# Another merge order of two batch items' steps in the second layer of a cross-attention kernel

### What is the reference?

```python
def _L1_xattn_ref(x, context, xa_mask, qn_w, ..., fc2_b):
    B, N, C = x.shape            # 64, 256, 256
    H = 16; D = C // H; scale = D ** (-0.5)
    xq = layer_norm(x, qn_w, qn_b)
    ctx = layer_norm(context, cn_w, cn_b)
    q = (xq @ q_w).reshape(B, N, H, D)
    kv = (ctx @ kv_w).reshape(B, M, 2, H, D)          # M = 120
    k, v = (kv[:, :, 0], kv[:, :, 1])
    attn = jnp.einsum('bnhd,bmhd->bhnm', q, k) * scale
    attn = jnp.where(xa_mask[:, None, :, :], neg, attn)
    attn = jax.nn.softmax(attn, axis=-1)
    out = jnp.einsum('bhnm,bmhd->bnhd', attn, v).reshape(B, N, C)
    x = x + out @ proj_w + proj_b
    h = layer_norm(x, n2_w, n2_b)
    return x + jax.nn.gelu(h @ fc1_w + fc1_b, approximate=False) @ fc2_w + fc2_b
```

### What was edited?

One list of run lengths is replaced, that of the second layer:

```diff
 RUNS = [
...
-    [0, 2, 1, 1, 1, 1, 3, 1, 1, 3, 1, 1, 5, 1, 5, 1, 3, 2, 1, 2, 1, 1, 1, 1, 6, 1, 1, 1, 1, 2, 1, 1, 1, 3],
+    [0, 1, 1, 3, 1, 1, 1, 2, 2, 1, 1, 1, 1, 2, 1, 1, 3, 1, 5, 1, 5, 2, 1, 1, 1, 1, 7, 1, 1, 2, 1, 1, 1, 3],
 ]
```

### What does the profiler show before the change?

The page is one execution under the profiler, slowest core; times in us unless marked ns, Lnnn a source line. Parts: engine busy times, 40 slices in busy tenths (PEclk is TensorE's granted clock), DMA queues, the critical chain, the costliest instruction groups (busy, mean ns, idle before and its releaser), DMA issues. The chain is left out here.

```text
span 6505.4 us, 135212 instructions
## 1 busy us (share of the span) xinstructions
PE 5621.8 (86%) x44572; PEld 4906.9 (75%) x44572; DVE 3353.5 (52%) x7521; ACT 3706.5 (57%) x6713; POOL 515.2 (8%) x588
## 2 busy tenths in 40 slices
PE   5999999999999999999999778888888888888887
PEld 4777888887877877877777667777777777777776
DVE  5555555555555555555555444444444444444443
ACT  2555555555555555555555346666666666666665
POOL 0000000000000000000000011111101111111110
PEclk7999999999999999999999879988889988899889
DMA  3434444343334444443334222221222111222211
GB/s 68 62 59 64 64 64 61 58 63 60 60 59 64 64 64 60 59 64 59 60 60 64 48 48 45 44 43 40 45 43 45 41 44 42 44 44 44 42 40 33
DMA packets 448904, 346.27 MB, mean 53 GB/s; under 512 B 164528, under 2 KB 447568, under 8 KB 448592
## 3 DMA queue, kind: packets, MB, share of 16 engines
q1 hardware_dynamic: 448592, 341.30, 31.0%
HBM read 59.00 MB, written 33.55 MB: 14 GB/s over the span
## 5 line engine op out<-in xcount | busy, mean ns | idle before, releaser
L811 DVE TENSOR_REDUCE L_neg<-L_ring 128x4 f32<-128x480 f32 (+2 forms) x1792 | 1115.4, 667 | 305.1 <-PE L_ring L979 129.0
L650 ACT ACTIVATE L_probs<-L_ring 120x512 f32<-120x512 f32 (+1 forms) x1792 | 971.5, 598 | 295.9 <-PE L_ring L1016 142.4
L788 DVE TENSOR_TENSOR L_big_lo<-L_split,L_big_hi 128x512 fp32r<-128x512 f32 x512 | 381.8, 746 | 950.6 <-ACT L_split L612 944.2
L629 ACT ACTIVATE L_qs<-L_ring 8x1024 fp32r<-8x1024 f32 x384 | 387.8, 1015 | 704.1 <-PE L_ring L998 695.7
L1013 PE MATMUL L_ring<-L_qs,L_ks 104*120 104x256 f32 (+1 forms) x3072 | 658.1, 316 | 124.5 <-ACT L_qs L629 121.7
L1013 PEld LDWEIGHTS L_ring<-L_qs,L_ks 104*120 104x120 f32 (+1 forms) x3072 | 499.8, 206 | 210.5 <-issue 157.4
L604 ACT ACTIVATE L_big_hi<-L_ring,L_b 128x256 fp32r<-128x256 f32 x1024 | 429.3, 470 | 353.0 <-PE L_ring L894 349.2
L894 PE MATMUL L_ring<-L_ht_hi,L_w_hi 128*128 128x256 f32 x2048 | 603.0, 294 | 4.3 <-DVEq L62 2.9
L894 PE MATMUL L_acc<-L_w_hi,L_big_hi 128*128 128x256 f32 x2048 | 594.4, 290 | 3.0 <-DVE L_big_lo L788 2.7
L894 PE MATMUL L_ring<-L_ht_hi,L_w_lo 128*128 128x256 f32 x2048 | 590.0, 288 | 0.0
L894 PE MATMUL L_ring<-L_ht_lo,L_w_hi 128*128 128x256 f32 x2048 | 589.9, 288 | 0.0
(11 more groups left out here) (197 smaller groups left out, 13515.5 us busy)
## 6 DMA issues: line engine op xcount, KB each, us to landing
L_qs<-L_probs SPq DMA_DIRECT2D x1152, 128.0 KB, 4.2
L_ks<-L_probs SPq DMA_DIRECT2D x384, 128.0 KB, 4.7
L_ks<-L_probs SPq DMA_DIRECT2D x768, 60.0 KB, 2.6
L_xin<-in_x SPq DMA_DIRECT2D x64, 256.0 KB, 3.7
middle<-L_x SPq DMA_DIRECT2D x64, 256.0 KB, 3.6
L_xin<-middle SPq DMA_DIRECT2D x64, 256.0 KB, 2.9
out<-L_x SPq DMA_DIRECT2D x64, 256.0 KB, 2.2
L_cin<-in_ctx SPq DMA_DIRECT2D x128, 120.0 KB, 2.7
```

The lines of the kernel that those rows point to most:

```text
L629: act.activation(v.qs[rows, :, :].rearrange("p (r t) n -> p t r n", t=KT)[:, what[2], :, :], bank_of(v, what)[rows, 0:SEQ].rearrange("p (a ...
L650: act.activation(probs_of(v, (a, g))[0:rows, 512 * n:512 * n + 512], bank_of(v, (*what, n))[0:rows, :], ACT.Exp, scale=DK ** -0.5).then_in ...
L788: last = dve.tensor_tensor(lo, v.full, hi.bitcast(F32), ALU.subtract)
L811: dve.tensor_reduce(out, scores, AX.X, ALU.max, negate=True).then_inc(v.maxed.sem, 1)
```

### How long did it take before?

| | |
|---|---|
| time, median of 3 runs | 6510.93 us (6507.16 to 6512.53) |
| the profiled execution, its own time | 6507.21 us |
| its span in the trace | 6505.4 us |
| busy in the span: PE / DVE / ACT / POOL | 5621.8 / 3353.5 / 3706.5 / 515.2 us |
| granted PE clock, mean over the span | 0.922 |

### Did it help?

The kernel now needs 6.5% less time.

The kernel after takes 6088.09 us (median of 4 runs, 6079.21 to 6090.56) against 6510.7 us before (median of 4, one more than in the table above): ratio 0.9349, 95% interval 0.9333 to 0.9365, or 423 us less.

A forecast was written before the change was run, and what follows sets the result against it. The pace was taken as set by TensorE in program order plus its idle time; per turn 2.4 us at copies plus 0.7 at the context, less 0.3, net 2.8, times 64 is 179 us, so 6332 us, range 6190 to 6450.

The forecast's parts named there:

- the waits that it counted on: TensorE's idle per second-layer turn: 1.96 us for the L_qs copy, 1.17 for the heads copy, 2.48 for the normalised context.
- idle time that TensorE would lose: Second layer, per turn: 2.4 us at copies plus 0.7 at the context, less 0.3 of new waits; net 2.8 us.
- a clock that stays up: TensorE's clock, granted at 0.90 before: the opposite case to the clock falling, would reach 6200 us; no separate chance given.
- waiting for the two copies: TensorE waits 1.96 us per turn for L_qs and 1.17 for heads; 2.4 of these 3.1 us expected back.
- the start of the turn: Wait for the normalised context, 2.48 us per turn: its statistics start one reduction later, behind added work; 0.7 us back.
- The 0.3 us for new waits at banks and norms: New waits for query normalisation and for ring banks held by paired Gelu splits take back about 0.3 us per turn.
- A ceiling: ScalarE's table loads, second layer: 4 fewer per turn remove 5.1 us, 328 us over 64 turns, a ceiling, not the gain.
- The way to slower: Turn start: more short VectorE waits drop TensorE's clock to about 0.84; 2.3 plus 1.1 us outweigh 2.8; 6550 us, slower 0.14.

### Why was the prediction wrong?

The prediction was 6332 us, within 6190 to 6450; measured were 6088 us. The direction and the waits that it counted on held, the size did not. Times per turn below are for one of the 64 passes through the second layer's merged list (a slot turn): 42.4 us before, 35.5 after.

**The main cause of the gain is the table loads.** Per turn, ScalarE makes 4.0 loads of 1.283 us instead of 8.0. With exponentials and Gelu grouped alone, and the old start of the turn, the kernel took 6196 us, 314 of the 423 us. With four loads per turn put back into the new order, by a one-element exponential between two Gelu steps, it took 6413 us, 325 us more than the kernel after; with a one-element Gelu there instead, which brings no load, 6059 us. So the new order with eight loads is worth 97 us, and the loads the rest. The new start of the turn alone made the kernel slower, 6542 us. The loads stood in ScalarE's chain ahead of two copies that TensorE needs, of the score maxima (tile L_qs) and of the heads' output (L_heads), and TensorE waited 3.1 us per turn for them; in the old order with Relu for Gelu, which needs no load, both waits were gone and the kernel took 6189 us.

**The step that failed is the clock.** The forecast added up only idle time that TensorE would lose, 2.8 us per turn. It held TensorE's busy time at 34.9 us per turn with the granted clock at 0.90; a clock that stays up stood beside the sum, with 6200 us, and the kernel came out below that too. In fact the clock rose to 0.96, and the same matmuls took 31.9 us: 3.0 us per turn that the sum did not have, more than its whole net gain. The whole spans say much the same: 6505.4 us at a mean clock of 0.922 and 6077.4 us at 0.945 are, as a mix of 1.2 and 2.4 GHz, 1015 and 669 us of slow time, half of which is lost; by this estimate the clock gave 173 us, 2.7 us per turn, about 40% of the gain. That the clock hangs on such a wait is shown by the old order with the 2.5 us wait for the normalised context filled with 20 extra matmuls: the clock rose to 0.96 and the kernel took 98 us less. The profile before had the evidence: a mean of 0.90 with windows at 0.50 right after windows in which TensorE waited.

**The idle time was mis-sized by 1.1 us.** Forecast were 2.8 us less per turn, measured 3.9. Of the 3.1 us of waiting for the two copies the forecast counted 2.4 as gained, and all 3.1 went. For the start of the turn it counted 0.7: the wait for the normalised context fell by 1.95 us, and 1.04 us of new waiting for the maxima came in, 0.9 net. The 0.3 us for new waits at banks and norms came in as 0.43 (0.26 us at the bank of a job that computes scores for the maxima, 0.17 us at a norm), but smaller waits for the query's tokens and the probabilities, 0.26 us in all, went too.

**"A ceiling" was wrong.** The forecast called the loads' own time, 5.1 us of ScalarE per turn or 328 us, a ceiling of what fewer loads can give. The grouping alone gave 314 us and, between the two kernels that differ in four loads per turn alone (one-element exponential or Gelu), lie 355 us. That is more than 328 because the clock came on top: TensorE's busy time is 33.2 against 31.7 us per turn in those two, its idle time 7.8 against 3.8.

**The way to slower** that was named, a start of the turn broken into more short waits that pull the clock down, does exist: it is what the new start does by itself, with a clock of 0.88 and 32 us lost. With the loads halved it doesn't come, and the start then gains 108 us; the new wait at a norm, 0.94 us per turn in the new start by itself, is 0.17 us there. The two parts of the change do not add up, and why they work on each other in this way stays open.

The Trainium skill's page "ScalarE: Activation LUTs", section "What ACT_TABLE_LOAD costs", gives 1283 ns for the load and about 1380 ns of drain with it, 2.66 us per switch. This case's trace agrees on the 1283 ns and shows no such drain on either side: a copy ends at 5006.18 us, the load starts at 5006.19, and the exponential starts at 5007.49. Measured end to end, the clock's share included, a load cost 1.4 us (355 us for four per turn).

### What carries over to other kernels?

Where an engine at two thirds load has a stretch in which it is full, look at what it does there that isn't work, and who waits for the copies behind it: here half the loads of function tables, 5 us per turn on an engine that was busy 1377 of 2100 us, were worth nearly 5%, and the new start of the turn, which loses 0.5% by itself, gained 1.7% on top. When a change takes waits off TensorE, put a term for the granted clock into the sum: estimate the time at the low level from the mean clock in the profile; here half of what disappeared, 2.8 us per turn, was to come back as busy time, and 3.0 us did. A gain or a loss of one part of a reordering says little about the whole, so measure the parts together as well as alone.

### What did the runs show of the hardware?

- More work made the kernel faster: 20 matmuls per turn, 2.5 us of busy time (282 ns a record, overlapping), in the 2.5 us wait for the normalised context took 98 us off the kernel before, by a clock of 0.96 instead of 0.90.
- A small Gelu of 0.19 us, twice per turn on ScalarE, made the new order faster, 6058.7 against 6088.1 us (ratios to the kernel before 0.9305 and 0.9349, whose intervals do not meet). The idle time is no smaller, 3.8 against 3.6 us per turn, but the mean clock over the whole span is 0.949 against 0.945. Taken as a mix of 1.2 and 2.4 GHz, that is 618 instead of 669 us of slow time; half of the difference, some 25 us, is enough for the 19 us between the two profiled spans (6058.4 and 6077.4 us). Why the clock stays up longer is open.
- Relu, Copy, Identity and the exponential ran without one load from 4000 to 5900 us of the kernel with Relu in the second layer. The Trainium skill's page "ScalarE: Activation LUTs", section "Table sets: the hidden batching unit", has cheap functions such as relu and copy in every table set; this run agrees.
